# A decoder layer: a low part ahead of a maximum, full-width output products, and a weight split spread over gaps

### Which function is being tuned?

```python
x = layernorm(x + self_attention(x))        # 32 heads of 16, causal, 256 keys
x = layernorm(x + cross_attention(x, ctx))  # 32 query heads of 128, 8 key/value heads, 64 keys
x = layernorm(x + ffn(x))                   # base product, plus low-rank experts, top 2 of 8

# cross attention, after the scores:
attn = softmax(scores)                          # (heads, q, 64)
out = einsum('bhqk,bhkd->bhqd', attn, v)
return out.reshape(B, Q, heads * 128) @ o_proj_w.T
```

### Which lines change?

In a self-attention unit VectorE takes the first low part between mask and maximum. The output products of chunks 0 to 6 are made 512 columns wide in one bank instead of 256 wide in two; chunk 7 keeps halves, in banks of its own, and VectorE adds the wide sum to the residual first. The high part of the base weights is taken in the loop's last round, before a normalisation, and their low part in two pieces, one between the last two normalisations.

```diff
-        OUT_BANKS = (7, 6)
+        OUT_BANK, LAST_OUT_BANKS = 7, (6, 2)
...
             for u in range(UNITS):
...
                 other_out(u)
                 if u + 2 < UNITS:
+                    score_mask(u + 2)
+                for p in vw_in(u)[:1]:
+                    vw_low(p)
+                if u + 2 < UNITS:
                     score_max(u + 2)
                 if u == 0:
                     key_means()
-                for p in vw_in(u):
+                for p in vw_in(u)[1:]:
                     vw_low(p)
...
+                if i == XG - 1:
+                    dve.wait_ge(d_base, 16)
+                    dve.wait_ge(q_mm, 4)
+                    nc.vector.tensor_copy(part[BASE_SLOTS[1]][:], raw[BASE_SLOTS[0]][:]).then_inc(base_hi, 1)
                 if i >= 2:
                     cross_norm(i - 2)
...
-            dve.wait_ge(d_base, 16)
-            dve.wait_ge(q_mm, 4)
-            nc.vector.tensor_copy(part[BASE_SLOTS[1]][:], raw[BASE_SLOTS[0]][:]).then_inc(base_hi, 1)
+            def base_low(ks):
+                dve.wait_ge(base_hi, 1)
+                tt(part[BASE_SLOTS[0]][:, ks], raw[BASE_SLOTS[0]][:, ks], part[BASE_SLOTS[1]][:, ks].bitcast(F32),
+                   ALU.subtract).then_inc(base_lo, 1)
+
             cross_scores(XG - 2)
             query_square(XG - 1)
             cross_max(XG - 2)
...
             cross_norm(XG - 2)
+            base_low(slice(0, 2))
             cross_norm(XG - 1)
             cross_low(XG - 2)
             cross_low(XG - 1)
-            dve.wait_ge(base_hi, 1)
-            tt(part[BASE_SLOTS[0]][:], raw[BASE_SLOTS[0]][:], part[BASE_SLOTS[1]][:].bitcast(F32), ALU.subtract
-               ).then_inc(base_lo, 1)
+            base_low(slice(2, KC))
 
             dve.wait_ge(x1_done, 1)
+            dve.wait_ge(y_mm, XG - 1)
+            tt(x1[:], x1[:], ps[:, OUT_BANK, :], ALU.add).then_inc(x1_out, 1)
+            dve.wait_ge(x1_out, 1)
             for half in range(2):
-                dve.wait_ge(y_mm, 2 * XG - 1 + half)
-                add_half(1, half, sum2, ps[:, OUT_BANKS[half], :], x1)
+                dve.wait_ge(y_mm, XG + half)
+                add_half(1, half, sum2, ps[:, LAST_OUT_BANKS[half], :], x1)
...
             def outputs(g, pairs=(0, 1)):
                 pe.wait_ge(xt_lo, g + 1)
+                for i in pairs:
+                    for n, (a, b) in enumerate(PASSES):
+                        last = mm(ps[:, OUT_BANK, :], xprobT[a][:, g % XT_SLOTS, i], vw[2 * g + i][b][:],
+                                  start=g == i == n == 0, stop=g == XG - 2 and i == 1 and n == 2)
+                if pairs[-1] == 1:
+                    last.then_inc(y_mm, 1)
+
+            def last_outputs():
+                pe.wait_ge(xt_lo, XG)
                 for half, outs in enumerate(E_HALVES):
-                    for i in pairs:
+                    for i in range(2):
                         for n, (a, b) in enumerate(PASSES):
-                            last = mm(ps[:, OUT_BANKS[half], outs], xprobT[a][:, g % XT_SLOTS, i], vw[2 * g + i][b][:, outs],
-                                      start=g == i == n == 0, stop=g == XG - 1 and i == 1 and n == 2)
-                    if pairs[-1] == 1:
-                        last.then_inc(y_mm, 1)
+                            last = mm(ps[:, LAST_OUT_BANKS[half], outs], xprobT[a][:, (XG - 1) % XT_SLOTS, i],
+                                      vw[2 * (XG - 1) + i][b][:, outs], start=i == n == 0, stop=i == 1 and n == 2)
+                    last.then_inc(y_mm, 1)
```

More of the change, by code:

```diff
@@ L170, in decoder_layer @@
             sem, ("ln_sum", "ln_mean", "ln_cen", "ln_stat", "ln_ve", "ln_eps", "ln_rstd", "ln_out", "out_act"))
-        x1_tr, x1_hi, x1_lo, x1_done = map(sem, ("x1_tr", "x1_hi", "x1_lo", "x1_done"))
+        x1_tr, x1_hi, x1_lo, x1_done, x1_out = map(sem, ("x1_tr", "x1_hi", "x1_lo", "x1_done", "x1_out"))
         wq_hi, wq_hi_dve, wq_lo, wq_lo_dve, q_mm, qn_sb, q_sq, q_ms, q_r = map(
@@ L576, in cross_high @@
                 if g >= XT_SLOTS:
-                    act.wait_ge(y_mm, 2 * (g - XT_SLOTS + 1))
+                    act.wait_ge(y_mm, g - XT_SLOTS + 1)
                 copy(xprobT[0][:, g % XT_SLOTS], heads(ps[:, turn_bank(g), 0:2 * P], 2)).then_inc(xt_hi, 1)
@@ L681, in _, with four_scores, score_mask @@
                 stack_out(f)
-            def score_max(u):
-                b = score_bank(u)
-                four = ps[:, b:b + 2, :].rearrange("p b (a k) -> p (b a) k", a=2)
+            def four_scores(u):
+                return ps[:, score_bank(u):score_bank(u) + 2, :].rearrange("p b (a k) -> p (b a) k", a=2)
+            def score_mask(u):
+                four = four_scores(u)
                 dve.wait_ge(s_mm, u + 1)
@@ L690, in score_max @@
                    ).then_inc(s_masked, 1)
+            def score_max(u):
                 dve.wait_ge(s_masked, u + 1)
-                nc.vector.tensor_reduce(cols(NEG + 4 * u, 4), four,
+                nc.vector.tensor_reduce(cols(NEG + 4 * u, 4), four_scores(u),
                                         AX.X, ALU.max, negate=True).then_inc(s_max, 1)
@@ L762, in spread @@
                 nc.vector.tensor_scalar(cols(first + 8, 1), cols(first + 7, 1), EPS, None, ALU.add).then_inc(ln_ve, 1)
-            score_max(0)
-            score_max(1)
+            for u in range(2):
+                score_mask(u)
+                score_max(u)
             stack_out(BY_DVE[-1])
@@ L1257, in _ @@
             outputs(left[3])
-            outputs(left[4])
+            last_outputs()
             for _ in range(KEEP_UP):
@@ L1278, in _ @@
             pe.wait_ge(base_hi, 1)
-            pe.wait_ge(base_lo, 1)
+            pe.wait_ge(base_lo, 2)
             pe.wait_ge(x2_hi, 1)
```

### What does the profiler show before the change?

How to read it: one execution, slowest core, us unless ns; L and a number is a source line. 1 busy time by engine, 2 the same in 40 slices (tenths; PEclk the granted TensorE clock), 3 DMA queues, 4 the chain that set the end, 5 groups by cost and what they waited for, 6 DMA issues and landing times.

```text
span 144.2 us, 2481 instructions; the slowest of 8 cores (141.8 to 144.2 us)
## 1 busy us (share of the span) xinstructions
PE 129.4 (90%) x825; PEld 89.4 (62%) x825; DVE 102.1 (71%) x221; ACT 86.4 (60%) x300; POOL 52.7 (37%) x37
## 2 busy tenths in 40 slices
PE   6579998999999989888998999999999998998950
PEld 2358867882443535344443288889989887896930
DVE  4289999159076796779632897689779697679761
ACT  3397545775758977877724337786848689721101
POOL 8400053300009999990790006613505312200101
PEclk9977999999999999999999999999999999999997
DMA  3899999999989999999991438788300000000002
GB/s 69 238 320 310 305 346 334 318 348 345 306 186 346 323 350 352 313 339 345 325 339 75 132 164 286 277 186 233 119 2 0 0 0 5 2 0 0 5 0 73
DMA packets 8510, 28.90 MB, mean 200 GB/s; under 512 B 1841, under 2 KB 2993, under 8 KB 5810
## 3 DMA queue, kind: packets, MB, share of 16 engines
q1 hardware_dynamic: 8208, 28.56, 61.4%
q10 hardware_dynamic: 290, 0.19, 0.4%
HBM read 28.48 MB, written 0.26 MB: 199 GB/s over the span
## 4 chain that ended last, share of the span: by engine, by line
PE 54%; DVE 19%; issue 9%; DMA 6%; SPq 4%; ACT 4%; POOL 1%; POOLq 1%; DVEq 0%; ACTq 0%
PE ps L1166 13%; PE ps L945 12%; PE ps L1088 7%; PE ps L1221 7%; DMA raw<-in_wqkv 6%; PE ps L987 5%; PE ps L1198 4%; DVE small L692 4%; SPq L285 4%; PE ps L961 3%; PE ps L1105 3%; DVE probT L699 2%; DVE vw L711 2%; DVE ps L689 2%; ACT xprob L571 2%
## 5 line engine op out<-in xcount | busy, mean ns | idle before, releaser
L351 POOL TENSOR_TENSOR small<-small 128x4 f32<-128x4 f32 (+1 forms) x12 | 16.6, 1385 | 65.3 <-DVE small L804 33.7
L1166 PE MATMUL ps<-part,x1T 128*128 128x512 f32 x96 | 25.3, 402 | 0.3 <-ACT x1T L410 0.3
L1088 PE MATMUL ps<-wo,vTx 128*64 128x512 f32 x64 | 17.0, 613 | 2.9 <-DVE vw L711 2.7
L1166 PEld LDWEIGHTS ps<-part,x1T 128*128 128x128 f32 x96 | 17.0, 189 | 3.5 <-issue 0.6
L347 POOL TENSOR_TENSOR part<-raw,part 128x2048 fp32r<-128x2048 f32 x4 | 18.2, 4542 | 0.3
L961 PE MATMUL ps<-part,xs 128*128 128x512 f32 x60 | 15.6, 407 | 2.9 <-ACT part L410 1.9
L483 ACT ACTIVATE prob<-ps,small 128x256 f32<-128x256 f32 x32 | 14.8, 484 | 1.7 <-DVE small L692 1.7
L961 PEld LDWEIGHTS ps<-part,xs 128*128 128x128 f32 x60 | 11.2, 193 | 6.3 <-ACT part L410 2.3
L410 ACT ACTIVATE vw<-ps 128x512 fp32r<-128x512 f32 x16 | 9.7, 608 | 8.1 <-PE ps L1088 8.1
L1221 PE MATMUL ps<-vw,xprobT 128*128 128x256 f32 x96 | 13.2, 289 | 0.0
L699 DVE COPY probT<-ps 128x512 f32<-128x512 f32 x8 | 5.5, 691 | 10.3 <-PE ps L945 10.3
(11 more groups left out here) (143 smaller groups left out, 247.9 us busy)
## 6 DMA issues: line engine op xcount, KB each, us to landing
wo<-in_woT SPq DMA_DIRECT2D x8, 1024.0 KB, 25.0
raw<-in_wqT SPq DMA_DIRECT2D x8, 1024.0 KB, 15.8
raw<-in_wqkv SPq DMA_DIRECT2D x12, 256.0 KB, 7.8
raw<-in_wvT SPq DMA_DIRECT2D x2, 1024.0 KB, 10.7
raw<-in_wkT SPq DMA_DIRECT2D x2, 1024.0 KB, 16.0
raw<-in_wout SPq DMA_DIRECT2D x1, 1024.0 KB, 24.7
raw<-in_baseT SPq DMA_DIRECT2D x1, 1024.0 KB, 6.1
xraw<-in_xT SPq DMA_DIRECT2D x2, 256.0 KB, 6.2
```

The costliest lines, as they stand in the source:

```text
L351: return nc.gpsimd.tensor_tensor(dst, src, cols(MHALF, n), ALU.pow)
L1088: last = mm(ps[XS * i:XS * (i + 1), vw_bank(p), :], key_of(vTx, g), wo[g][:, 2 * (p % 2) + i], start=True, stop=True)
L1166: last = mm(ps[:, g % 2, :], x1T[a][:, k], w[:, k], start=first and n == 0, stop=final and n == len(ks) * len(passes) - 1)
```

### How long did it take before?

| | us |
|---|---|
| time, median of 3 runs (lowest to highest) | 146.16 (145.88 to 146.34) |
| the profiled execution's own time | 146.03 |
| its span, slowest core (all cores 141.8 to 144.2) | 144.2 |
| TensorE matmuls busy | 129.4 |
| VectorE busy | 102.1 |
| ScalarE busy | 86.4 |
| self-attention units 43 to 71: TensorE, VectorE, ScalarE busy | 25.1, 21.6, 22.4 |
| the same stretch: busy share of the DMA engines | 0.99 |
| cross-attention loop 83 to 113: TensorE, VectorE busy | 30.0, 24.4 |
| behind the loop 121 to 131: TensorE, VectorE busy | 9.8, 7.7 |
| period of a unit (copy of the second half at 55.15, then 60.15) | 5.0 |
| exponentials of one unit, with their sums, on ScalarE (58.25 to 60.05) | 1.8 |
| copy of the base weights to their high part, on VectorE at 120.44 | 1.22 |

### What was predicted before the run?

The self-attention units were taken as bound by a relay between engines, not by one engine. The terms -2.4 +0.2 -0.3 -0.4 +0.2 summed to -2.7 us, so 143.4 us, range 142.4 to 145.0 us.

### Did it help?

The kernel now needs 1.0% less time.

The changed kernel takes 144.61 us (median of 20 runs), the kernel of before in the same comparison 146.16 us. The ratio is 0.9896, with a 95% interval of 0.9874 to 0.9918: about 1.5 us faster, where 2.7 us were forecast and 142.4 to 145.0 us was the forecast range.

A forecast was written before the change was run, and what follows sets the result against it.

The forecast's parts named there:

- The wait for VectorE's low part goes: Self-attention units: with the low part ahead of the maximum, TensorE's wait of up to 2.7 us over five units goes.
- The delayed maximum costs little: Self-attention units: the maximum ends 0.7 us later, but exponentials began 0.5 us after it, so they slip only slightly.
- a new ring of maximum, exponentials, eviction and low part: Self-attention units: these four with hand-overs take about 4.45 us a unit, against 5.0 before; 2.4 us won in all.
- The weight traffic takes back 0.2 us: Self-attention units: weight traffic is near its full rate and the seventh and eighth output tiles are needed earlier; 0.2 us lost.
- Full width saves 0.3 us in the loop: TensorE-bound loop: full-width instead of half-width output matmuls in three chunks save 0.3 us.
- The base split brings 0.4 us at the end and costs 0.2 us at the normalisations: Behind the loop: moved copy and split low part end the last sum 0.4 us earlier; the normalisation before loses up to 0.2.
- The strongest way to slower: Weights no earlier, exponentials delayed 0.2 us per maximum, two normalisations held 0.2 us each: about 147.2 us; chance of slower 0.05.

### Why was the prediction right, and where it was wrong?

The time was forecast at 143.4 us, with a range of 142.4 to 145.0 us, and came out at 144.61 us. The direction was right and the time lies in the range, but only 1.5 of the forecast 2.7 us came. That the time lies in the range is partly luck: the part behind the query loop gave 0.5 us more than forecast, and without that the time would have been about 145.1 us (an estimate, 144.61 plus 0.5), outside the range.

The measured gain has two causes of about equal size. One is the low part moved ahead of the maximum in the self-attention units: alone it brought 1.0 us (0.5 to 1.5), where 2.2 us were forecast. The other is everything else: without the moved low part the changed kernel was still 0.9 us faster (0.4 to 1.4). Of this the base weight work taken out of VectorE's path gave 0.7 us and the full-width products 0.2 us. What was missing against the forecast is in the self-attention units, where in the profiled execution late output weights took back 2.4 of the 2.7 us won.

- *The wait for VectorE's low part goes.* Right. TensorE waited for it 2.7 us in five units before; in the changed kernel it waited for it nowhere.
- *The delayed maximum costs little and a new ring of maximum, exponentials, eviction and low part sets 4.45 us a unit.* The first half is right. The ring did not set the pace: where weights were in time, units followed each other mostly every 4.3 us (5.0 before), and on the core where this lasted longest TensorE was busy for 27.60 of 28 us, so it had become the limit itself.
- *The weight traffic takes back 0.2 us.* This step failed. I named it and then sized it by feeling. In the profiled executions the stretch from the first value weights to the first query product fell by 0.41 us in the mean (39.81 to 39.40), not by 2.2; over all executions the moved low part was worth 0.84 to 0.94 us in the mean span of the cores. TensorE waited 2.50 us a core for output weights, 0.12 us before. The profile said it beforehand: a DMA share of 0.99 for 28 us means that the tiles arrive on a schedule which no faster engine moves, and one core of the kernel before had already waited 0.96 us for a tile. With the loads in their old order, this stage had no more to give than the slack of its latest tile.
- That weights are the cause is shown from several sides. With the low part moved alone, the kernel of before waited 2.35 us for weights and gained 0.4 us in that stretch of the profiled execution. Loading two output weight tiles earlier in the kernel of before brought nothing clear of noise (ratio 0.9975, 0.9939 to 1.001). In the changed kernel, leaving out the 1 MB load of one query weight tile ahead of the late tile, so that one chunk is computed from other weights, brought the stretch to 37.1 to 37.9 us on four cores and the ratio to 0.9786 (0.9734 to 0.9839), on a chip with slower loads; and the two loads earlier, with nothing left out, brought the waits down to 0.25 us. Those earlier loads won no time (ratio 0.9895, 0.9839 to 0.9952), since the tile that they pushed back made GpSimd's last split of query weights run into VectorE's centring (the subtraction of the mean in the normalisation that follows): 2.65 us instead of 0.62 us on one core.
- *Full width saves 0.3 us in the loop.* Too high: 0.17 us. I took 1.40 us for six wide products from a neighbouring stage; these took 1.44 us, against 1.49 us for the halves.
- *The base split brings 0.4 us at the end and costs 0.2 us at the normalisations.* Wrong in both terms. Nothing was paid: the copy lay in VectorE's wait for the exponentials, and the next normalisation began 1.0 us behind the last query product as before. The scores behind the copy then started 0.64 us sooner against the same mark; the last output product came 0.43 us sooner, 0.38 us with the split alone. The shorter work before the last sums gave 0.30 us more. With the split alone the ratio was 0.9969 (0.9940 to 0.9999), and the two stretches behind the loop had 0.69 of the changed kernel's 0.73 us.
- *The strongest way to slower, exponentials delayed and no gain on TensorE,* did not come. The weights did arrive no earlier, but TensorE gained until it ran out of them, and the moved base work held no normalisation.

So two sizing errors partly cancelled: 1.3 us (by all executions) to 1.8 us (by the profiled ones) too much in front, 0.5 us too little behind. Still open is the exact share of the first stretch, since it varies with the arrival of weights from core to core (38.7 to 40.0 us in the changed kernel) and between executions; the low part moved alone gave a ratio of 0.9929 with the wide interval of 0.9894 to 0.9963.

### What carries over to other kernels?

Before pricing a removed wait, ask what ends next: where the DMA share of the stretch is 1.0, take from the trace when each tile lands and when the faster schedule would want it, and count only the difference. Moving a load forward pushes another one back, so look at who uses that one, and whether the engine made late holds something that the critical engine needs. Work that sits between an engine and its next input is best placed in that engine's own wait: here a copy of 1.22 us moved by one place was free.

### What did the runs show of the hardware?

A long GpSimd operation blocked a short VectorE one completely instead of slowing it in proportion. Two subtractions of 128x256 that read and write SBUF took 0.62 us with GpSimd idle and up to 2.65 us while GpSimd subtracted 128x2048; the single record is 2,389 ns instead of 350 ns (columns: count, min/median/max ns, first and last start; centring lines of core 7, earlier loads):

```profile
L756 DVE TENSOR_SCALAR cen<-sum,small x4: 341/350/2389, 77.7 to 129.4; 128x256 f32<-128x256 f32 x4
```

They ended 0.41 us after GpSimd did. The Trainium skill, SBUF — State Buffer, section Who interferes with whom, states this as a rule: one port pair is shared by the two engines, and against a VectorE instruction in a two-port mode, which `tensor_scalar` can enter, whoever issues first holds it for the whole instruction, and the other blocks fully. The trace agrees. Not every VectorE operation was held: the sums just before, which read PSUM, took their usual 0.42 us each beside the same GpSimd operation, and a `tensor_scalar` of 128x1 between them and the centring its usual 0.21 us.

TensorE's clock did not react alike to like idle times. After a wait of 1.38 us for the centring, core 2 was granted 0.57 of full speed in the mean over the next 4.0 us, between the levels 1.2 and 2.4 GHz, while core 7, which had waited 1.68 us, kept 1.00. In the changed kernel the 2.4 us wait for weights of core 3 left the clock at 1.00.

The rate at which weights arrived differed between two chips: 321 to 331 GB/s a core against 330 to 341 GB/s at the same full DMA share, and the same kernel of before took 147.47 us on the one and 146.06 us on the other. Whether the chip or the occasion makes the difference is not shown.
